# Decays of a state-space scan: running sums spread by DMA as rows, relu and exp on ScalarE, in place of matmuls

## The diff under test

In the set-up a third product gives the running sum of the logarithms of decay within each chunk. It is kept per token in `scalars` (`RUN`, in place of `DA`), turned by four transposes, and stored to DRAM as rows. For each tile SyncE loads these rows spread over all partitions: `wide` (1 MB) for the pairs of tokens and `pairs` (512 KB) for the sums up to a token. ScalarE makes exp(-relu(run_s - run_t)) with one relu for each head (bias from `now`) and one exp for all four; the exponential for `c_fade` reads `pairs`. The matmuls into `seg_ps` and `fade_ps`, and GpSimd's `segments`, go. `seg_ps` has two buffers, and ScalarE makes the decays of a chunk two chunks ahead instead of one. The diff, cut to its core:

```diff
@@ set-up @@
+                    nc.tensor.matmul(sum_ps[2][:], upto[:], flat, start=True, stop=True).then_inc(sums_done, 1)
                     nc.tensor.matmul(sum_ps[1][:], ones[:], flat, start=True, stop=True).then_inc(sums_done, 1)
+                    pe.wait_ge(run_done, 1)
+                    for b in range(SUBS):
+                        last = nc.tensor.transpose(turn_rows[:, b, :], run[:, chunk(b, CH)], const.ident[:])
+                    last.then_inc(run_turned, 1)
...
-                    nc.vector.tensor_copy(scalars[:, :, DA, :], da[:]).then_inc(dt_step, 1)
+                    dve.wait_ge(sums_done, 2)
+                    nc.vector.tensor_copy(run[:], sum_ps[2][:]).then_inc(run_done, 1)
+                    nc.vector.tensor_copy(scalars[:, :, RUN, :], sum_ps[2][:].rearrange("p (s h) -> p s h", h=HEADS)
+                                          ).then_inc(dt_step, 1)
+                    dve.wait_ge(run_turned, 1)
+                    nc.vector.tensor_copy(rows_out[:], turn_rows[:]).then_inc(rows_made, 1)
...
+                    sp.wait_ge(rows_made, 1)
+                    sp.dma_start(rows_dram.rearrange("o (b r t) -> (o r) b t", b=SUBS, t=CH), rows_out[:]
+                                 ).then_inc(rows_kept, 16)
+                    sp.wait_ge(rows_kept, 16)
@@ tiles, SyncE @@
+                def load_rows(t, k):
+                    at = placed(sp, t)
+
+                    sp.wait_ge(mix_exp, LEAD + SUBS * (t - 1))
+                    sp.dma_start(wide[k][:].rearrange("p u h t -> p (u h t)"),
+                                 rows_dram[0:1, bass.ds(at * ROWS, ROWS)].to_broadcast([CH, ROWS])
+                                 ).then_inc(wide_loaded[k], 16)
+                    by_pair = rows_dram[0:1, bass.ds(at * ROWS, ROWS)].rearrange("o (g q t) -> o g q t", q=2, t=CH)
+                    for q in range(2):
+                        sp.dma_start(pairs[k][NS * q:NS * (q + 1), :, :],
+                                     by_pair[:, :, q, :].to_broadcast([NS, SUBS * HALVES, CH])
+                                     ).then_inc(wide_loaded[k], 16)
@@ tiles, TensorE: decays() and its calls go @@
-                    for p in range(HALVES):
-                        pair = da_wide[k][:, sub(u), 2 * p:2 * p + 2, :].rearrange("s h n -> s (h n)")
-                        last = nc.tensor.matmul(fade_ps[:, p, :], pair, upto[:], start=True, stop=True)
-                    last.then_inc(fade_done, 1)
-                    pe.wait_ge(mix_done, LEAD + c)
-                    pe.wait_ge(da_upto_done, LEAD + c + 1)
-                    nc.tensor.matmul(seg_ps[:].rearrange("s h t -> s (h t)"), after[:],
-                                     da_upto[u][:].rearrange("j h t -> j (h t)"), start=True, stop=True
-                                     ).then_inc(seg_done, 1)
@@ tiles, ScalarE @@
-                def decays(t, u):
+                def decays(t, k, u):
                     c = 4 * t + u
-                    act.wait_ge(fade_done, LEAD + c + 1)
+                    if u == 0:
+                        act.wait_ge(wide_loaded[k], 3 * 16 * loads(t, k))
+                        act.wait_ge(now_done, LEAD + t + 1)
+
+                    act.wait_ge(mix_done, LEAD + c - 1)
+                    for h in range(HEADS):
+                        last = nc.scalar.activation(seg_ps[u % 2][:, h, :], wide[k][:, sub(u), h, :], ACT.Relu,
+                                                    bias=now[k][:, sub(u), RUN, h:h + 1], scale=-1.0)
+                    last.then_inc(gap_done, 1)
 
                     act.wait_ge(y_done, LEAD + c - SUBS + 1)
-                    nc.scalar.activation(c_fade[u][:], fade_ps[:], ACT.Exp).then_inc(c_exp, 1)
-                    act.wait_ge(seg_done, LEAD + c + 1)
-                    nc.scalar.activation(seg_ps[:], seg_ps[:], ACT.Exp).then_inc(mix_exp, 1)
+                    nc.scalar.activation(c_fade[u][:], pairs[k][:, HALVES * sub(u):HALVES * (sub(u) + 1), :], ACT.Exp
+                                         ).then_inc(c_exp, 1)
+                    act.wait_ge(gap_done, LEAD + c + 1)
+                    nc.scalar.activation(seg_ps[u % 2][:], seg_ps[u % 2][:], ACT.Exp, scale=-1.0).then_inc(mix_exp, 1)
...
                 def tile(t, k):
-                    decays(t, 1)
+                    decays(t, k, 2)
                     if before:
                         squares(t - 1)
-                    decays(t, 2)
+                    decays(t, k, 3)
                     if after_this:
                         silus(t, 1 - k)
-                    decays(t, 3)
                     if before:
                         rstds(t, "MS", t - 1)
                     if after_next:
                         taken(t, "X0", 0)
                         taken(t, "X1", 1)
                     if after_this:
-                        decays(t + 1, 0)
+                        decays(t + 1, 1 - k, 0)
                     if after_next:
                         taken(t, "BC", 2)
+                    if after_this:
+                        decays(t + 1, 1 - k, 1)
@@ tiles, GpSimd: segments() and its calls go @@
-                    nc.gpsimd.tensor_tensor(da_upto[u][:], upto[:].unsqueeze(1).to_broadcast(wide),
-                                            now[k][:, sub(u), DA, :].unsqueeze(2).to_broadcast(wide), ALU.mult
-                                            ).then_inc(da_upto_done, 1)
-                    if u == 0:
-                        nc.gpsimd.tensor_copy(da_wide[k][:], now[k][:, :, DA, :].unsqueeze(3).to_broadcast(
-                            [CH, SUBS, HEADS, NS])).then_inc(da_wide_done, 1)
```

More of the change, by code:

```diff
@@ L1959, in build_ssd @@
     ALMOST_ONE = 1.0 - 2.0 ** -23
-    DT, DA, LEFT, DCH = range(4)
+    DT, RUN, LEFT, DCH = range(4)
     edge = TILE if back else 0
@@ L1981, in sub @@
         return SUBS - 1 - u if back else u
+    ROWS = SUBS * HEADS * CH
+    rows_dram = nc.dram_tensor(name + "_rows", (1, NT * ROWS), F32, kind="Internal").ap()
     with Part(nc, name) as part:
@@ L2005, in build_ssd @@
             dt_ps = pre.ps("dt_ps", [CH, NT * SUBS, HEADS])
-            sum_ps = [pre.ps(f"sum_ps{k}", [CH, TILE]) for k in range(2)]
+            sum_ps = [pre.ps(f"sum_ps{k}", [CH, TILE]) for k in range(3)]
+            turn_rows = pre.ps("turn_rows", [CH, SUBS, CH])
+            run = pre.sb("run", [CH, TILE])
+            rows_out = pre.sb("rows_out", [CH, SUBS, CH])
             BLOCK = TOK // 2
@@ L2016, in build_ssd @@
             (loaded, made, heads_done, step, exp_done, projected, dt_step, e_done, small_done, log_done, da_done,
-             sums_done, sums_exp) = pre.sems(
+             sums_done, sums_exp, run_done, run_turned, rows_made, rows_kept) = pre.sems(
                 "loaded made heads_done step exp_done projected dt_step e_done small_done log_done da_done "
-                "sums_done sums_exp")
+                "sums_done sums_exp run_done run_turned rows_made rows_kept")
             xh_loaded = pre.sems("xh_loaded0 xh_loaded1")
@@ L2100, in _ @@
                                          ACT.Exp).then_inc(sums_exp, 1)
-                    act.wait_ge(sums_done, 2)
+                    act.wait_ge(sums_done, 3)
                     nc.scalar.activation(scalars[:, :, DCH, :], sum_ps[1][:].rearrange("p (s h) -> p s h", h=HEADS),
@@ L2146, in build_ssd @@
         now = [part.sb(f"now{k}", [CH, SUBS, 4, HEADS]) for k in range(2)]
-        da_upto = [part.sb(f"da_upto{u}", [CH, HEADS, CH]) for u in range(SUBS)]
+        wide = [part.sb(f"wide{k}", [CH, SUBS, HEADS, CH]) for k in range(2)]
+        pairs = [part.sb(f"pairs{k}", [CH, SUBS * HALVES, CH]) for k in range(2)]
         mix = [part.sb(f"mix{u}", [CH, HEADS, CH]) for u in range(SUBS)]
@@ L2152, in build_ssd @@
         b_tok = [part.sb(f"b_tok{k}", [CH, 2, NS]) for k in range(2)]
-        da_wide = [part.sb(f"da_wide{k}", [CH, SUBS, HEADS, NS]) for k in range(2)]
         c_fade = [part.sb(f"c_fade{u}", [CH, HALVES, CH]) for u in range(SUBS)]
@@ L2161, in build_ssd @@
         pre_ps = part.ps("pre_ps", [CH, TILE])
-        seg_ps = part.ps("seg_ps", [CH, HEADS, CH])
-        fade_ps = part.ps("fade_ps", [CH, HALVES, CH])
+        seg_ps = [part.ps(f"seg_ps{k}", [CH, HEADS, CH]) for k in range(2)]
         turn_ps = part.ps("turn_ps", [CH, 3, CH])
@@ L2168, in build_ssd @@
         (pre_filled, pre_drained, tail_done, xbc_done, tap0_done, conv_step, conv_done, silu_done, now_done,
-         da_upto_done, seg_done, mix_exp, mix_done, cb_raw, cb_done, turned, xdt_done, xdd_done, b_tok_done,
-         fade_done, c_exp, c_fade_done, y_done, state_new, state_done, skipped, gated, squared, square_added, log_done, rstd_done,
+         mix_exp, mix_done, cb_raw, cb_done, turned, xdt_done, xdd_done, b_tok_done,
+         gap_done, c_exp, c_fade_done, y_done, state_new, state_done, skipped, gated, squared, square_added, log_done, rstd_done,
          normed, state_kept) = sems = part.sems(
```

(73 more changed lines are left out.)

## What the kernel has to compute

```
def _segsum(t):
    L = t.shape[-1]
    cs = jnp.cumsum(t, -1)
    seg = cs[..., :, None] - cs[..., None, :]
    mask = jnp.tril(jnp.ones((L, L), bool))
    return jnp.where(mask, seg, -jnp.inf)
...
Acs = jnp.cumsum(dAc, axis=2)
Lmat = jnp.exp(_segsum(dAc.transpose(0, 1, 3, 2)))
Y_diag = jnp.einsum('bcln,bcsn,bchls,bcshp->bclhp', Cc, Bc, Lmat, xc)
decay_st = jnp.exp(Acs[:, :, -1:, :] - Acs)
states = jnp.einsum('bcln,bclh,bclhp->bchpn', Bc, decay_st, xc)
...
Y_off = jnp.einsum('bcln,bchpn,bclh->bclhp', Cc, prev, jnp.exp(Acs))
```

## Baseline

| what | value |
|---|---|
| time, median of 3 | 9390.81 us |
| the profiled execution: time, span | 9390.45 us, 9388.6 us |
| whole span, busy: TensorE, VectorE, ScalarE, GpSimd | 84%, 76%, 51%, 54% |
| forward pass 7400 to 7600 us, busy: TensorE | 173.37 us |
| the same, VectorE | 152.67 us |
| the same, ScalarE | 117.86 us |
| the same, GpSimd | 136.50 us |
| the same, granted TensorE clock | 0.97 of full |
| `seg_ps`, `fade_ps` matmuls in that stretch | 56 and 111 records, 31.1 and 20.9 us |
| between two tiles' first table loads (7402.42, 7430.21) | 27.79 us |
| ScalarE idle ahead of `c_fade` in that stretch | 38.8 us, for `fade_ps` |
| a 256 KB load into `normed` tiles, to landing | 3.5 us |

### One profiled run, no edit

The page is one execution under the profiler, slowest core; times in us unless marked ns, Lnnn a source line. Parts: engine busy times, 40 slices in busy tenths (PEclk is TensorE's granted clock), DMA queues, the critical chain, the costliest instruction groups (busy, mean ns, idle before and its releaser), DMA issues. The chain is left out here.

```text
span 9388.6 us, 115465 instructions
## 1 busy us (share of the span) xinstructions
PE 7886.2 (84%) x26503; PEld 3659.6 (39%) x26503; DVE 7111.8 (76%) x9882; ACT 4767.3 (51%) x8521; POOL 5047.2 (54%) x3150
## 2 busy tenths in 40 slices
PE   4888888888888888886887999998878888888878
PEld 1333333333333333332333444443544444544435
DVE  3999999999999999995665888886127776577741
ACT  3555555555555555554005555555326555455551
POOL 0888888888888888882671000000006666366620
PEclk7999999999999999998998999999879999799989
DMA  2333333333333333332001000000420000100005
GB/s 84 90 94 90 92 94 93 93 93 94 91 91 92 94 93 94 93 90 60 0 0 54 1 10 10 1 1 3 144 76 11 9 9 7 46 9 9 9 3 179
DMA packets 288119, 541.07 MB, mean 58 GB/s; under 512 B 40234, under 2 KB 41846, under 8 KB 283158
## 3 DMA queue, kind: packets, MB, share of 16 engines
q1 hardware_dynamic: 287766, 537.41, 18.7%
HBM read 490.83 MB, written 46.47 MB: 57 GB/s over the span
## 5 line engine op out<-in xcount | busy, mean ns | idle before, releaser
L1071 POOL TENSOR_TENSOR m_seen<-m_state,m_c_wide 128x1024 f32<-128x1024 f32 x1024 | 2408.9, 2358 | 633.7 <-DVE m_state L984 574.3
L752 PE MATMUL m_y_ps<-m_seen,k_ident 128*128 128x512 f32 x4096 | 2126.5, 644 | 2.5 <-POOL m_seen L1071 2.5
L860 ACT ACTIVATE m_fade_ps<-m_dt,m_decay 128x512 f32<-128x512 f32 x2051 | 1396.1, 687 | 1207.2 <-DVE m_state L984 1206.4
L984 DVE TENSOR_TENSOR_SCAN m_state<-m_fade_ps,m_carried,m_driven 128x512 f32<-128x512 f32 x1536 | 1887.1, 1266 | 95.1 <-ACT m_fade_ps L860 95.1
L752 PEld LDWEIGHTS m_y_ps<-m_seen,k_ident 128*128 128x128 f32 x4096 | 816.9, 204 | 875.2 <-issue 771.3
L1530 ACT ACTIVATE at_weight<-at_score_ps,at_below 128x512 f32<-128x512 f32 x1024 | 704.0, 688 | 640.7 <-PE at_score_ps L1468 519.7
L959 DVE TENSOR_TENSOR m_driven<-m_dtu,m_b_ps 128x1024 f32<-128x1024 f32 x768 | 918.9, 1203 | 60.7 <-POOL m_dtu L1046 60.7
L741 PE MATMUL m_b_ps<-m_bc,m_pick 128*128 128x512 bf16 x770 | 310.5, 410 | 548.2 <-DVE m_driven L959 548.2
L1555 DVE TENSOR_TENSOR at_w_low<-at_weight,at_w_high 128x512 f16<-128x512 f32 x1024 | 731.8, 715 | 35.2
L984 DVE TENSOR_TENSOR_SCAN m_state<-m_fade_ps,m_carried,m_pooled 128x512 f32<-128x512 f32 x512 | 633.1, 1267 | 48.4 <-ACT m_fade_ps L860 45.7
L1063 POOL TENSOR_TENSOR m_pooled<-m_dtu,m_b_copy 128x1024 f32<-128x1024 f32 x256 | 603.0, 2355 | 26.5 <-DMA m_b_copy<-rows_dram 21.8
(11 more groups left out here) (509 smaller groups left out, 15012.0 us busy)
## 6 DMA issues: line engine op xcount, KB each, us to landing
m_c_wide<-rows_dram SPq DMA_DIRECT2D x1027, 256.0 KB, 3.3
m_b_copy<-rows_dram SPq DMA_DIRECT2D x257, 256.0 KB, 4.0
f2x_ring<-in_L_ffn_weight SPq DMA_DIRECT2D x32, 1024.0 KB, 5.9
f3x_ring<-in_L_ffn_weight SPq DMA_DIRECT2D x32, 1024.0 KB, 5.5
normed_dram<-ln_normed SPq DMA_DIRECT2D x97, 256.0 KB, 2.0
m_normed<-normed_dram SPq DMA_DIRECT2D x66, 256.0 KB, 3.5
k_x<-in_x SPq DMA_DIRECT2D x8, 1024.0 KB, 12.5
m_again<-normed_dram SPq DMA_DIRECT2D x32, 256.0 KB, 3.4
```

Source lines behind the costliest of these rows:

```text
L752: nc.tensor.matmul(y_ps[h][:], const.ident[:], seen[:, n % AHEAD, h, :], start=False, stop=(n == NS - 1)).then_inc(y_done, 1)
L860: nc.scalar.activation(fade_ps[k % BANKS][:], dt[v][:, h, :], ACT.Exp, scale=decay[:, h, n:n + 1]).then_inc(fade_done, 1)
L984: nc.vector.tensor_tensor_scan(state[:, n % AHEAD, h, :], fade_ps[(2 * n + h) % BANKS][:], source, carried[v][:, h, n:n + 1], ALU.mult, AL ...
L1071: nc.gpsimd.tensor_tensor(seen[:, n % AHEAD, :, :], state[:, n % AHEAD, :, :], c_wide[:, n % AHEAD, :].unsqueeze(1).to_broadcast([CH, HALV ...
```

## A guess before measuring

It took the in-order loop of TensorE and ScalarE through one projection bank as the bound: exposed decays net nothing, 25 us returned in the tiles, 16 us paid in set-up, about -10 us in sum, hence 9382 us, range 9305 to 9465.

## Measured

Slower: a run takes 1.2% more time than it did.

The changed kernel takes 9508.56 us (median of 4, 9501.48 to 9511.97) against 9390.51 us of the kernel before: 1.0125 times as long, 95% interval 1.0112 to 1.0137. It is slower by 118 us, though TensorE and GpSimd do less. The profiled execution of after has a span of 9499.8 us, 111.2 us more than that of before.

What follows compares the result with a forecast made beforehand.

Steps and rivals of the forecast that it cites:

- TensorE's relief mostly turns into waiting: State-space tiles: TensorE loses products worth some 1.6 us a chunk, 6.4 us a tile, but most of that becomes waiting.
- Two exposed chunks of decays cost 3.4 to 4.2 us, where three cost 3.7 us before: ScalarE's loop per tile: two chunks' decays stay exposed, at 1.7 to 2.1 us each; net against before, nothing.
- A relu takes 0.2 to 0.3 us: ScalarE, four more relus a chunk: each takes 0.2 to 0.3 us back to back, with a bias.
- Less work for GpSimd and earlier projections return 0.4 us a tile: State-space tiles: less GpSimd work beside VectorE and earlier projections may return 0.4 us a tile, 25 us in all.
- The set-up pays 8 us a pass: Set-up of each pass: another product, transposes, copies and a 256 KB store cost about 8 us, 16 us in all.
- TensorE's clock stays as it was: TensorE in the tiles: the sum has no term for a changed granted clock; a fall is named only as a risk.
- strongest way to slower: Tile loop: TensorE's clock falls in parts, or relus take 0.4 us; either adds about 1 us a tile; slower 0.33.

## Afterwards

### Why the prediction was wrong

**The main cause.** The change puts four relus a chunk on ScalarE, and those of the next tile's first chunk stand ahead of the copy that frees the projection bank. TensorE, which no longer has the removed products to do, waits 2.19 us for that copy where it waited 0.69 us before. In every second tile its granted clock falls to half there (1.2 GHz of 2.4). The output projection then takes 3.78 us in place of 1.98 us, with the mix, the skip and the squares of the tile behind it. The sum over the tiles shows it: ScalarE waited 63.3 us for the mix in 700 us of the changed kernel's loop. With products of the removed kind put into that one wait the figure is 36.4 us and the time 9405.4 us in place of 9508.6 us. With the wait made shorter by moving those relus behind the copy the kernel took 9310.5 us.

That the clock costs this much, and not the length of the wait alone, follows from the run with products put into the wait. ScalarE's order, its relus and the copy's place are unchanged there, TensorE has more to do, and 103 of the 118 us are gone. The output projection's longest matmul went from 1222 to 697 ns.

Nor does a wait of nearly that length lower the clock by itself. With products like all the removed ones put back, TensorE still waited 1.84 us ahead of each output projection, and none ran at half clock; that kernel took 9411.1 us.

The Trainium skill says in "TensorE: Matmul & The Clock Gate", section "A second HAM failure mode: psum-queue depth-cycling", of a bf16 kernel that short idle times between groups of matmuls made the clock swing between half and full and cost throughput, while the median matmul still ran at full clock. The trace agrees on the swing: projections of one shape lasted from 592 to 1222 ns. It differs in the median of the output projection, which was 879 ns.

Point by point:

- *TensorE's relief mostly turns into waiting.* Right: with the relus left out, putting all of TensorE's load back cost nothing (9306.0 us with it, 9313.9 us without). Of the 6.4 us a tile by which the prediction put TensorE's relief, 1.4 us came back in the loops of the kernel with the first chunk's decays moved behind the copy.
- *Two exposed chunks of decays cost 3.4 to 4.2 us, where three cost 3.7 us before.* Right for the work: 1.99 and 1.96 us, 3.95 us in sum. But the 3.7 us held 1.07 us of ScalarE's waits (0.33, 0.40 and 0.34 us); with the wait of 0.69 us counted likewise the two took 4.64 us. With TensorE's load put back, so that the clock stayed at 0.97, the loops were 13.7 us longer than before, 0.2 us a tile. The step also looked at ScalarE's time alone: ahead of the last copy 0.8 us became 1.99 us, and TensorE's wait for that copy went from 0.69 to 2.19 us.
- *A relu takes 0.2 to 0.3 us.* A little low: 352 ns each, 1.23 us for four in a row, 0.31 us each.
- *Less work for GpSimd and earlier projections return 0.4 us a tile.* Not seen with the decays where the change puts them, and not measured by itself: with TensorE's load put back and the relus in place the loop came out 0.2 us a tile longer.
- *The set-up pays 8 us a pass.* Too high: 4.6 us.
- *TensorE's clock stays as it was.* This is the step that failed. The sum has no term for the clock: it held it at the level of before, 0.97, for an engine that was losing about a fifth of its instructions and gaining a longer wait. It fell to 0.78. The prediction did name a falling clock as its strongest way to slower, at about 1 us a tile and 9460 us (its own sum with 64 us added gives 9446 us). Measured between the changed kernel and the one with the removed load put back, it was 93.9 us over 62 tile periods, 1.5 us a tile.

So about 97 us of the loss go with the clock (9508.6 against 9411.1 us with the load put back), and some 20 us stay at a clock of 0.97: in its profiled execution 14 us of the loops and 10 us of set-up, less some 5 us in stages that the change does not touch. The runs also allow a finer split, if their differences are taken to add up. With the first chunk's decays behind the copy the change gains 80 us; putting them ahead of it costs 95 us with the output projection at full clock (9405.4 against 9310.5 us); and the half clock behind that wait costs another 103 us.

The loads show no part in it. No ScalarE instruction that reads them waited for them in the changed kernel, 1 MB landed in 5.2 us (median; 9.4 us at most), and the kernel with the first chunk's decays moved behind the copy keeps all the loads and is 80 us faster than the kernel before.

What stays open is why the clock falls in one tile and not in the next after the same wait of 2.19 us, though the two alternate strictly. In the tiles between, and in the kernels with products in the wait or with the later decays, the trace shows it fall at or shortly behind another wait, of 1.68 us for VectorE's `sf_state`. That this stretch costs little is argued from the times (at 0.97, with the whole load back, the kernel was no faster than at 0.88), not tested by itself.

### What to carry to other kernels

Before taking work from TensorE, look at which waits it will then have, and at what stands directly behind the longest: a clock that falls there is paid by the next matmuls on the loop, and one that falls elsewhere may cost little. In a loop that is closed through one bank and several in-order engines, place added work behind the instruction that another engine waits for, into the engine's own idle time. Here one moved call made the difference between 1.25% slower and 0.9% faster. To tell a clock effect from a dependency, put matmuls that nobody reads into the suspected wait: if more work makes the kernel faster, and the matmuls behind the wait shorter, it is the clock.

### What the runs showed of the hardware

- The mean granted clock does not say what the clock costs. At 0.88 (products in the one wait) the kernel took 9405.4 us, and at 0.97 (the whole load back) 9411.1 us. At 0.89 (first chunk's decays behind the copy) it took 9310.5 us.
- One and the same wait can leave the clock up or bring it down. After 2.19 us of waiting the output projection ran at full and at half clock in strict turn (1.98 and 3.78 us). After 1.84 us, with the whole load back, it ran at full clock every time.
- The relus lasted 343 to 373 ns one by one, but four in a row took 1.23 us, 0.31 us each: they overlap.
- The 1.5 MB more of loads a tile, at a share of 0.22 of the DMA engines in the loop in place of 0.03, slowed nothing that these runs could show.
